# Small VectorE steps rewritten with a pointer operand; the logit difference moved into tanh; one sum for the two logit parts

**Profiler page.** How to read it: one execution, slowest core, us unless ns; L and a number is a source line. 1 busy time by engine, 2 the same in 40 slices (tenths; PEclk the granted TensorE clock), 3 DMA queues, 4 the chain that set the end, 5 groups by cost and what they waited for, 6 DMA issues and landing times.

```text
span 211.1 us, 3180 instructions
## 1 busy us (share of the span) xinstructions
PE 201.8 (96%) x870; PEld 146.8 (70%) x870; DVE 167.2 (79%) x345; ACT 123.0 (58%) x288; POOL 166.4 (79%) x213
## 2 busy tenths in 40 slices
PE   6999499899999999999999999999999999999993
PEld 6755256576678776877678776877678777878872
DVE  3579789999997698779896898779897799655344
ACT  3666895749654676446935677346424644785520
POOL 2799769898699499987999699986999584367573
PEclk9999969999999999999999999999999999999999
DMA  5899959800000000000000000000000000000001
GB/s 158 240 375 378 386 139 186 154 0 2 0 3 25 0 0 28 3 25 0 10 15 9 20 0 25 3 25 2 2 25 0 28 0 25 25 2 30 25 25 50
DMA packets 8513, 12.91 MB, mean 61 GB/s; under 512 B 1280, under 2 KB 5808, under 8 KB 8496
## 3 DMA queue, kind: packets, MB, share of 16 engines
q1 hardware_dynamic: 7952, 10.61, 14.8%
q0 software_dynamic: 544, 2.10, 5.6%
HBM read 8.51 MB, written 2.10 MB: 50 GB/s over the span
## 4 chain that ended last, share of the span: by engine, by line
PE 81%; DMA 4%; SPq 4%; DVE 3%; ACT 3%; issue 3%; DVEq 0%; ACTq 0%
PE Y L749 16%; PE M L770 12%; PE M L772 11%; PE M L771 11%; PE Y L750 8%; DMA x_sb<-in_x 4%; PE T L714 4%; PE Y L744 3%; PE R L798 3%; PE Y L770 3%; PE Y L772 3%; PE Y L771 3%; PE Y L746 2%; PE R L811 2%; SPq L353 1%
## 5 line engine op out<-in xcount | busy, mean ns | idle before, releaser
L331 POOL TENSOR_TENSOR kv<-vT,cT 128x512 f32<-128x512 f32 x63 | 68.6, 1109 | 4.8 <-DVE vT L989 4.8
L749 PE MATMUL Y<-kv,toep 128*128 128x512 f32 x108 | 56.4, 603 | 0.3 <-DVE z_sb L889 0.2
L889 DVE TENSOR_TENSOR z_sb<-Y,cT 128x512 f32<-128x512 f32 x64 | 43.3, 684 | 15.4 <-PE Y L750 11.4
L482 POOL TENSOR_TENSOR we_f<-we_f,ge 128x256 f32<-128x256 f32 x60 | 44.3, 738 | 8.3 <-ACT we_f L612 3.0
L770 PE MATMUL M<-we_hi,xnT_hi 128*128 128x512 f32 x104 | 45.9, 441 | 0.0
L772 PE MATMUL M<-we_hi,xnT_lo 128*128 128x512 f32 x104 | 41.0, 394 | 0.0
L771 PE MATMUL M<-we_lo,xnT_hi 128*128 128x512 f32 x104 | 40.9, 393 | 0.0
L899 DVE TENSOR_REDUCE mixT<-z_sb 128x256 f32<-128x2304 f32 x16 | 40.7, 2543 | 0.0
L750 PEld LDWEIGHTS Y<-kv,toep 128*128 128x128 f32 x108 | 20.8, 193 | 26.5 <-issue 26.5
L625 ACT ACTIVATE ge<-M,gate 128x256 f32<-128x256 f32 x52 | 21.7, 468 | 25.2 <-issue 14.7
L750 PE MATMUL Y<-kv,toep 128*128 128x256 f32 x108 | 32.7, 385 | 0.0
(11 more groups left out here) (112 smaller groups left out, 351.8 us busy)
## 6 DMA issues: line engine op xcount, KB each, us to landing
cT<-in_ctxt SPq DMA_DIRECT2D x8, 256.0 KB, 7.0
we_f<-in_we SPq DMA_DIRECT2D x4, 512.0 KB, 9.0
we_lo<-we_f POOLq DMA_DIRECT2D x2, 1024.0 KB, 9.9
out<-we_f SPq DMA_DIRECT2D x16, 128.0 KB, 1.7
toep<-in_toep SPq DMA_DIRECT2D x3, 512.0 KB, 8.2
x_sb<-in_x SPq DMA_DIRECT2D x3, 512.0 KB, 7.9
toep<-in_toep SPq DMA_DIRECT2D x2, 256.0 KB, 4.9
x_sb<-in_x SPq DMA_DIRECT2D x2, 128.0 KB, 2.2
```

Source lines behind the costliest of these rows:

```text
L331: return eng.tensor_tensor(kv[:, (HG * g + h) % KVS], vi, cj, ALU.mult)
L482: pool.tensor_tensor(acc2[:, a], acc2[:, a], ge[:, n % GES], ALU.add).then_inc(sum_s, 1)
L749: pe.matmul(y, toep[:, n % H, 0:P], m, start=True, stop=False)
L889: dve.tensor_tensor(z_sb[:, tile % 2, q, :, :, 0:J], Y[n % Y_BANKS][:].rearrange("p n (j i) -> p n j i", i=J), ci.broadcast_to([P, NB, J, ...
```

**Timings so far.**

| what | value |
|---|---|
| time, median of 3 runs | 213.52 us (213.41 to 213.76) |
| the profiled execution's own time, and its span | 212.88 us, 211.1 us |
| busy: TensorE, VectorE, GpSimd, ScalarE | 201.8, 167.2, 166.4, 123.0 us |
| chain that ended last: TensorE, DMA, VectorE, ScalarE | 81%, 4%, 3%, 3% of the span |
| `diff` (L946), 8 steps of 128x2 | 5.3 us in all |
| `shift` (L856), 7 steps of 128x2 | 4.7 us in all |
| `shift1` (L923), 8 steps of 128x2 | 2.9 us in all |
| ScalarE's rounding of the router weights (L690), 128x16 | 0.20 us, at 34.76 us |
| ScalarE's `tanh` (L584), 8 steps of 128x2 | 1.6 us in all |

**Computes.**

```python
def _layernorm(x, axis=-1, eps=1e-05):
    m = jnp.mean(x, axis=axis, keepdims=True)
    v = jnp.var(x, axis=axis, keepdims=True)
    return (x - m) / jnp.sqrt(v + eps)
...
        kv = vr[:, :, :, None, :] * x2r[:, :, None, :, :]
        k_f = jnp.fft.rfft(k.astype(jnp.float32), n=fft_size)
        y = jnp.fft.irfft(jnp.fft.rfft(kv, n=fft_size) * k_f[None, :, None, None, :], n=fft_size)[..., :L]
        y = y + kv * skip
        out = jnp.einsum('bhijl,bhil->bhjl', y, x1r)
...
        logits = jnp.einsum('bsd,de->bse', x, Wr)
        w, sel = jax.lax.top_k(logits, K_TOP)
        w = jax.nn.softmax(w, axis=-1)
        gate = jnp.einsum('bsk,bske->bse', w, jax.nn.one_hot(sel, E, dtype=w.dtype))
        for e in range(E):
            out = out + gate[..., e:e + 1] * (jnp.einsum('bsd,df->bsf', x, We[e]) + be[e])
...
    x = x + jnp.tanh(g_xattn[0]) * _L0_xattn_ref(_layernorm(x, axis=-1), L0_xattn_k, fside_S2_0, ctx_2048, ctx_2048, 8)
    x = x + jnp.tanh(g_ffn[0]) * _L0_ffn_ref(_layernorm(x, axis=-1), L0_ffn_Wr, L0_ffn_We, L0_ffn_be)
```

**Change tried.**

`shift` and `shift1`, each one `scalar_tensor_tensor` over two columns with two tensors in SBUF, become one `tensor_scalar` for each column, in which `rstd` is a pointer operand. VectorE's subtraction `diff` goes; `tanh` takes the second logit as input and the first as bias, once for each tile, with router weights that ScalarE halves first. The two parts of the logits, formerly copied and added, are summed by one reduction straight from PSUM. The squares of ScalarE's row statistics are written over `copied`, so the next tile's copy waits for them. Left out of the diff are declarations of tensors and semaphores.

```diff
@@ -513,7 +511,7 @@
                     pool.dma_start(we_lo[:, :, es_], we_f[:, :, es_], accum_op=ALU.add).then_inc(we_lo_s[k], 16)
                 if slot == OTHER_REST:
                     pool.wait_ge(wr_hi_s, 1)
-                    pool.tensor_tensor(wr_parts[:, :, 1], wr_f[:], wr_parts[:, :, 0], ALU.subtract).then_inc(wr_lo_s, 1)
+                    pool.tensor_tensor(wr_parts[:, :, 1], wr_half[:], wr_parts[:, :, 0], ALU.subtract).then_inc(wr_lo_s, 1)
                 if slot == ADD_BE_REST:
                     rest = slice(0, NT * E)
                     pool.wait_ge(be_hi_s, 1)
...
@@ -529,11 +527,10 @@
         def _(act):
             def row_stats_act(n):
                 row = x_sb[:, n]
-                after(act, mean_s, n - NT)
+                after(act, square_s, n - NT)
                 act.activation(copied[:], row, ACT.Copy, scale=1.0 / L, accum_out=mv[:, n, 0:1]).then_inc(mean_s, 1)
                 act.wait_ge(mean_s, n - NT + 1)
-                after(act, square_s, n - NT)
-                act.activation(squares[:], row, ACT.Square, bias=mv[:, n, 0:1], scale=-1.0, accum_out=mv[:, n, 1:2]).then_inc(square_s, 1)
+                act.activation(copied[:], row, ACT.Square, bias=mv[:, n, 0:1], scale=-1.0, accum_out=mv[:, n, 1:2]).then_inc(square_s, 1)
 
             def root_group(g):
                 o = slice(NT * g, NT * (g + 1))
...
@@ -547,10 +544,10 @@
 
             def normalise(g, t):
 
-                act.wait_ge(shift_s, scale_count(g, t))
+                n = NT * g + t
+                act.wait_ge(shift_s, n + 1)
                 if g > 0:
                     act.wait_ge(turn_s, turn_count(V, g - 1, NT - 1))
-                n = NT * g + t
                 act.activation(v_sb[:, t], x_sb[:, n], ACT.Identity, bias=shift[:, n:n + 1], scale=rstd[:, n:n + 1]).then_inc(v_s, 1)
 
             def keep_v(g):
...
@@ -567,10 +564,10 @@
                 act.activation(sd1[:], mv1[:, :, 1], ACT.Sqrt, bias=eps[:]).then_inc(sd1_s, 1)
 
             def normalise1(g):
-                act.wait_ge(shift1_s, g + 1)
                 if g > 0:
                     act.wait_ge(turn_s, turn_count(XN, g - 1))
                 for t in range(NT):
+                    act.wait_ge(shift1_s, NT * g + t + 1)
                     act.activation(xn[:, t], x1[:, g % 2, t], ACT.Identity, bias=shift1[:, t:t + 1], scale=rstd1[:, t:t + 1]).then_inc(xn_s, 1)
 
             def round_xn(g):
...
@@ -580,9 +577,11 @@
 
             def logistic(g):
 
-                act.wait_ge(diff_s, g + 1)
-                act.activation(tdiff[:], diff[:], ACT.Tanh, scale=0.5).then_inc(tdiff_s, 1)
-                act.wait_ge(tdiff_s, g + 1)
+                after(act, wts_s, TOP * g)
+                for t in range(NT):
+                    act.wait_ge(top_s, NT * g + t + 1)
+                    act.activation(tdiff[:, t:t + 1], top8[:, t, 1:2], ACT.Tanh, bias=top8[:, t, 0:1], scale=-1.0).then_inc(tdiff_s, 1)
+                act.wait_ge(tdiff_s, NT * (g + 1))
                 act.wait_ge(gains_s, 2)
                 after(act, gk_s, g)
                 for k in range(TOP):
...
@@ -687,7 +686,9 @@
                     act.activation(experts(we_lo, n, k), experts(we_f, n, k), ACT.Copy, scale=-1.0).then_inc(we_neg_s, 1)
                 if slot == WE_ROUND + LB * WE_PARTS:
                     act.wait_ge(wr_in, 16)
-                    act.activation(wr_parts[:, :, 0], wr_f[:], ACT.Copy).then_inc(wr_hi_s, 1)
+                    act.activation(wr_half[:], wr_f[:], ACT.Copy, scale=0.5).then_inc(wr_half_s, 1)
+                    act.wait_ge(wr_half_s, 1)
+                    act.activation(wr_parts[:, :, 0], wr_half[:], ACT.Copy).then_inc(wr_hi_s, 1)
                     act.wait_ge(be_in, 16 * PARTS * NT)
                     act.activation(be_r[:].rearrange("p b f -> p (b f)"), be_f[:].rearrange("p b f -> p (b f)"), ACT.Copy).then_inc(be_hi_s, 1)
 
...
@@ -853,8 +854,8 @@
                 dve.wait_ge(sd_s, n)
                 dve.reciprocal(rstd[:, o], sd[:, o]).then_inc(rstd_s, 1)
                 dve.wait_ge(rstd_s, n)
-                dve.scalar_tensor_tensor(out=shift[:, o], in0=mv[:, o, 0], scalar=-1.0, in1=rstd[:, o],
-                                         op0=ALU.mult, op1=ALU.mult).then_inc(shift_s, 1)
+                for c in range(o.start, o.stop):
+                    dve.tensor_scalar(shift[:, c:c + 1], mv[:, c, 0:1], rstd[:, c:c + 1], -1.0, ALU.mult, ALU.mult).then_inc(shift_s, 1)
 
             def biased(g, t):
 
...
@@ -920,8 +921,8 @@
                 after(dve, xn_s, NT * g)
                 dve.reciprocal(rstd1[:], sd1[:]).then_inc(rstd1_s, 1)
                 dve.wait_ge(rstd1_s, g + 1)
-                dve.scalar_tensor_tensor(out=shift1[:], in0=mv1[:, :, 0], scalar=-1.0, in1=rstd1[:],
-                                         op0=ALU.mult, op1=ALU.mult).then_inc(shift1_s, 1)
+                for t in range(NT):
+                    dve.tensor_scalar(shift1[:, t:t + 1], mv1[:, t, 0:1], rstd1[:, t:t + 1], -1.0, ALU.mult, ALU.mult).then_inc(shift1_s, 1)
 
             def rest_xn(g):
 
...
@@ -932,18 +933,15 @@
             def top_two(g):
 
                 dve.wait_ge(logit_s, g + 1)
-                parts = R[:, 0:NT * 2 * E].rearrange("p (b k e) -> p b k e", b=NT, k=2)
-                dve.tensor_copy(logits_hi[:], parts[:, :, 0]).then_inc(lhi_s, 1)
-                dve.wait_ge(lhi_s, g + 1)
-                dve.tensor_tensor(logits[:], parts[:, :, 1], logits_hi[:], ALU.add).then_inc(lcopy_s, 1)
+                parts = R[:, 0:NT * 2 * E].rearrange("p (b k e) -> p b e k", b=NT, k=2)
+                dve.tensor_reduce(logits[:], parts, op=ALU.add, axis=mybir.AxisListType.X).then_inc(lcopy_s, 1)
                 dve.wait_ge(lcopy_s, g + 1)
+                after(dve, tdiff_s, NT * g)
                 for t in range(NT):
                     dve.max(top8[:, t], logits[:, t]).then_inc(top_s, 1)
                 for t in range(NT):
                     dve.wait_ge(top_s, NT * g + t + 1)
                     dve.max_index(idx8[:, t], top8[:, t], logits[:, t]).then_inc(idx_s, 1)
-                after(dve, tdiff_s, g)
-                dve.tensor_tensor(diff[:], top8[:, :, 0], top8[:, :, 1], ALU.subtract).then_inc(diff_s, 1)
                 dve.wait_ge(idx_s, NT * (g + 1))
                 after(dve, gk_s, g)
                 if g == 0:
```

More of the change, by code:

```diff
@@ L188, in build @@
         wr_f = sb("wr_f", [P, LB, E])
+        wr_half = sb("wr_half", [P, LB, E])
         wr_parts = sb("wr_parts", [P, LB, 2, E], F32R)
@@ L204, in build @@
         copied = sb("copied", [P, L])
-        squares = sb("squares", [P, L])
         mv = sb("mv", [P, TILES, 2])
@@ L229, in build @@
         xnT_lo = sb("xnT_lo", [P, 2, NT, LB, P], F32R)
-        logits_hi = sb("logits_hi", [P, NT, E])
         logits = sb("logits", [P, NT, E])
@@ L233, in build @@
         idx8 = sb("idx8", [P, NT, 8], U32)
-        diff = sb("diff", [P, NT])
         tdiff = sb("tdiff", [P, NT])
@@ L263, in build @@
         we_hi_s, we_lo_s = sem("we_hi_ready"), [sem(f"we_lo_ready{k}") for k in range(2)]
-        wr_hi_s, wr_lo_s = sem("wr_hi_ready"), sem("wr_lo_ready")
+        wr_half_s, wr_hi_s, wr_lo_s = sem("wr_halved"), sem("wr_hi_ready"), sem("wr_lo_ready")
         stats_s, mv_s, sd_s = sem("stats_ready"), sem("mean_var_ready"), sem("sd_ready")
@@ L279, in build @@
         xhi_s, xlo_s = sem("xnT_hi_ready"), sem("xnT_lo_ready")
-        logit_s, lhi_s, lcopy_s, top_s, idx_s = sem("logit_parts_ready"), sem("logits_hi_ready"), sem("logits_ready"), sem("top_ready"), sem("index_ready")
-        diff_s, tdiff_s, wts_s = sem("diff_ready"), sem("tdiff_ready"), sem("weights_ready")
+        logit_s, lcopy_s, top_s, idx_s = sem("logit_parts_ready"), sem("logits_ready"), sem("top_ready"), sem("index_ready")
+        tdiff_s, wts_s = sem("tdiff_ready"), sem("weights_ready")
         hit_s, gk_s, gate_s = sem("hit_ready"), sem("gate_of_k_ready"), sem("gate_ready")
```

**After the run.** New time over old: 0.9945, so faster.

| | kernel before | kernel after |
|---|---|---|
| median time, 20 runs each | 212.76 us (211.79 to 213.76) | 212.05 us (210.38 to 214.06) |
| ratio to before | | 0.9945 (0.9927 to 0.9964) |
| profiled execution, its span | 212.88 us, 211.1 us | 210.38 us, 208.6 us |
| VectorE, GpSimd, ScalarE busy | 167.2, 166.4, 123.0 us | 163.2, 165.7, 126.0 us |

What follows compares the result with a forecast made beforehand. The prediction took TensorE to bound the kernel, busy for 201.8 of 211.1 us. Its terms, 0.7 + 0.2 + 0.8 - 0.4 = 1.3 us less, gave 212.2 us, with a range of 210.9 to 213.3 us.

Steps and rivals of the forecast that it cites:

- The wait for GpSimd: Group 2's shift at 22.71 us: its 2.57 us read as waiting for four GpSimd products; two pointer steps of some 0.15 us expected.
- one of them is on the path: Among VectorE's small steps, only the shift of group 2 at 22.71 us was taken to delay normalising and TensorE's transposes.
- the steps that give nothing back: VectorE's other small steps, off the path: the difference's 5.3 us and most of the two shifts should save no time.
- Normalising and transposing of group 2 0.7 us earlier: After group 2's shift with a pointer operand, ScalarE's normalising and TensorE's transposes were to start 0.7 us earlier.
- Half of the clock's 1.7 us: TensorE's low clock from 26 to 32 us lost some 1.7 us; half, 0.8 us, was counted as spared by a shorter gap.
- the forecast's terms (0.7, 0.2, 1.7, less 0.4): Earlier normalising 0.7, TensorE's wait removed by earlier VectorE sums 0.2, low clock 1.7, less ScalarE's additions 0.4 us.
- its 211.4: The forecast time in us for the case that the low clock stretch after TensorE's gap is gone.
- ScalarE's extra work, 0.3 to 0.4 us back: Ahead of the normalised rows: a 0.20 us step on router weights and about 0.1 us more waiting cost 0.3 to 0.4 us.
- The subtraction's 5.3 us: VectorE's difference, off the path: its 5.3 us should vanish from VectorE's busy time and give nothing back.

**Why the prediction was nearly right, and for which step it was not.**

The forecast was 212.2 us (210.9 to 213.3), a saving of 1.3 us from 213.52, the median of three executions. The median came out at 212.05 us, but beside one of 212.76 before, over twenty: the saving was 0.7 us by the medians and 1.2 us by the ratio of 0.9945. That the time itself was met within 0.15 us is in part luck of that starting value.

**What made the kernel faster.** Two of VectorE's small steps near the start, the `shift` of row group 2 and the `shift1` of group 0, no longer wait for GpSimd. With both of them alone changed to a pointer operand, and nothing else of the change, the kernel took 0.9941 of the time before (0.9909 to 0.9972); the whole change took 0.9945 (0.9927 to 0.9964), and 0.9954 (0.9925 to 0.9983) when timed beside it. The same edit frees a third step, the `shift` of group 1, which took 0.92 us before (from 11.61 us) and 0.33 with a pointer. TensorE had waited 0.36 us for it, but as it then waits for group 2 in any case, until that group's rows have come, this alone moves nothing behind. The later groups' steps are freed too, but TensorE did not wait for them: in the profiles before and after, the time from the transposes of `xn` of group 0 to the end is 172.1 us alike, and the whole difference lies ahead of them (39.03 and 36.49 us).

**The wait for GpSimd was read rightly.** The forecast took the 2.57 us of one `shift` over two columns as a wait for four GpSimd products, and expected some 0.3 us for two pointer steps. They took 0.34 us beside the same products. Split into columns but left with two tensors, the step still ended only where a product ended (0.29 us for the first column, 1.10 for the second), so the kind of operand decides whether it waits. The split by itself already shortened the wait, to 1.31 us for both, and how much of the final gain it alone would give with both shifts is not shown. By the Trainium skill, page "SBUF — State Buffer", section "Who interferes with whom", a VectorE instruction with two SBUF inputs contends with a GpSimd instruction that reads SBUF, and one with at most one SBUF input, outside the two-port modes, does not. These traces agree: 145 to 1100 ns for one column of `shift` with two tensors, 202 to 215 ns with a pointer.

**The step that failed: "one of them is on the path".** The forecast put the second shift, `shift1`, with the steps that give nothing back, since from 27 us on TensorE waited for other engines for only 1.1 us; in the trace before, `shift1` at 37.66 us had taken only 0.18 us. With the first shift alone changed, the kernel gained nothing (0.9992, 0.9961 to 1.0024): the work came 2.8 us earlier to `shift1`, which then waited 2.15 us for GpSimd, and TensorE waited 2.85 us and ran at half clock after it. With the first shift alone undone in the new kernel the gain was gone as well (1.0024, 0.9988 to 1.0060). The two are a pair; the sum came out by luck, because the change freed both, and not because the one stall was worth it.

**Normalising and transposing of group 2 0.7 us earlier.** It was 0.8 us in the profile (24.50 against 25.31 us, 25.63 against 26.46).

**Half of the clock's 1.7 us.** The forecast took a low clock after the gap to cost 1.7 us, and half of that to be spared because the gap would shrink from 2.75 to 2.0 us. The size was right, the reason only in part. After the change 9 of 20 executions kept their clock and took 210.4 to 211.2 us, the others 212.0 us and more. Two profiles of the new kernel, one of either kind, differ by 1.8 us of span, 0.1 us of which was there before the clock fell. But the gap was not 2.0 us: it was 0.37 us in a profiled execution that kept the clock and 2.59 us in one that did not. In both TensorE's transposes of group 2 came at nearly the same time (25.63 and 25.73 us), since they follow the landing of that group's rows (ScalarE began on them at 18.59 and 18.68 us); what differed was how early TensorE had finished its work ahead of them (25.26 and 23.14 us). And the clock is worth much only with the stalls gone: when idle transposes in the gap of the old kernel kept it at 1.00, the time stayed at 212.8 to 213.2 us, beside a median of 213.1. With the clock kept the forecast's terms (0.7, 0.2, 1.7, less 0.4) give 2.2 us, so 211.3 us and not its 211.4; the profile that kept the clock was 2.5 us shorter in span than the one before, the one that did not 0.7 us, where the terms give 0.5.

**ScalarE's extra work, 0.3 to 0.4 us back.** TensorE's wait ahead of the transposes of `xn` grew from 0.88 to 1.15 us, the right order (0.91 us with both shifts changed and nothing else). In the time it can't be told: without the router's parts the median was 212.32 us, with them 212.31 us.

**The subtraction's 5.3 us vanish from VectorE's busy time.** They did not. VectorE's busy time fell by 4.0 us in all, the shifts' part included. The next step with two tensors, `hit`, rose from 182 to 647 ns in the mean; the two together fell from 6.8 to 5.2 us. That this gives nothing back was right.

**What stays open.** Why one execution of the same program reaches the gap later than another, and so keeps its clock, was not tried; nor why four executions with the first shift undone took 215 us at nearly full clock. One profile shows TensorE's transposes of group 1 at 15.33 us where another has 13.21, in the same program.

**What to carry to other kernels.**

A tiny step that takes many times its least duration in some places of a trace is waiting for something; look at all steps of that form on the path, also those that happened to run free in the one execution that was traced, and free them together. Freeing one moves the work behind it in time, and the next may fall on a busy stretch. When a step alone gives nothing, look where its saving went before calling the mechanism wrong.

**What was not expected of the hardware.**

A VectorE step with two tensors does not always get in at the first end of a GpSimd product. The one over two columns began at 22.71 us, products ended at 23.21 and 24.24 us (each took 1.07 us, and the next had begun 0.04 to 0.05 us before), and it ended only at 25.28, with the last of the four at 25.26. One over a single column that began at 22.85 us got in at the first end, at 23.12 us, in 0.29 us. Two more steps over two columns each missed one end: one began at 23.95 us, a product ended at 24.15, and it ended at 25.18 with the next (25.16); the other began at 23.67 us, with ends at 24.46 and 25.48, and ended at 25.49. By the Trainium skill, page "SBUF — State Buffer", section "SBUF: two separate sides", whichever of the two instructions starts first gets the shared ports for the whole instruction, and the other is blocked. The step over a single column agrees; the one over two does not, as it waited while two products that began after it, at 23.17 and 24.19 us, ran to their ends, and there the measurement decides.

A TensorE gap of 3.02 us and one of 2.59 us were each followed by a stretch at a granted clock of 0.50 (a mean of 0.72 from 26 to 32 us in both). A gap of 2.34 us ahead of the transposes of group 2, in the kernel with the first shift alone changed, was not:

```profile
26.00:32.00 6.00, 6.00 (x24) 3.78 (x23) 5.48 (x13) 5.50 (x13) 4.22 (x5) 1.00 0.77 192
```
